# A decoder of two layers: order of loads, splits and bank pairs at the heads of three stages

**Trace summary.** The page is one execution under the profiler, slowest core; times in us unless marked ns, Lnnn a source line. Parts: engine busy times, 40 slices in busy tenths (PEclk is TensorE's granted clock), DMA queues, the critical chain, the costliest instruction groups (busy, mean ns, idle before and its releaser), DMA issues. The chain is left out here.

```text
span 3109.5 us, 46978 instructions
## 1 busy us (share of the span) xinstructions
PE 2713.6 (87%) x17744; PEld 1856.0 (60%) x17744; DVE 1674.5 (54%) x2976; ACT 1408.1 (45%) x2589; POOL 1287.2 (41%) x834
## 2 busy tenths in 40 slices
PE   7999999799599964888885899998999999878993
PEld 5665656465599962454453555664665565447993
DVE  3544444433455544666674567667657657632334
ACT  6867675431144422665553344444434434223441
POOL 3656565401155530111111466656656656302331
PEclk9999999899599986999997899999999999978997
DMA  2000000010387754443321000000000000014663
GB/s 82 1 1 1 1 1 1 23 58 1 103 233 233 234 176 100 93 77 61 78 34 57 11 11 21 11 9 23 8 11 8 17 8 7 11 65 170 214 213 121
DMA packets 156719, 200.95 MB, mean 65 GB/s; under 512 B 29264, under 2 KB 123728, under 8 KB 156496
## 3 DMA queue, kind: packets, MB, share of 16 engines
q1 hardware_dynamic: 146496, 175.61, 20.1%
q0 software_dynamic: 8064, 22.03, 2.4%
q10 hardware_dynamic: 1936, 0.30, 0.1%
HBM read 166.96 MB, written 27.79 MB: 63 GB/s over the span
## 5 line engine op out<-in xcount | busy, mean ns | idle before, releaser
L2586 POOL TENSOR_TENSOR c_es<-c_es,c_E 128x1024 f32<-128x1024 f32 x186 | 443.9, 2386 | 170.8 <-ACT c_E L2691 156.5
L2788 DVE TENSOR_REDUCE c_half_max<-bank 128x2 f32<-128x1024 f32 x256 | 312.9, 1222 | 195.6 <-PE bank L2993 190.1
L1606 ACT ACTIVATE e_hT<-bank,e_b1s 128x256 f32<-128x256 f32 x336 | 159.7, 476 | 344.3 <-PE bank L1633 343.9
L1644 PE MATMUL bank<-e_w2s,e_hT 128*128 128x256 f32 x1344 | 303.5, 379 | 0.0
L2691 ACT ACTIVATE c_E<-bank 128x1024 f32<-128x1024 f32 x256 | 249.2, 1025 | 102.7 <-PE bank L3019 102.7
L1644 PEld LDWEIGHTS bank<-e_w2s,e_hT 128*128 128x128 f32 x1344 | 249.0, 190 | 30.6
L3032 PE MATMUL bank<-c_E,c_V 128*64 128x512 f32 x1024 | 253.5, 617 | 0.0
L1986 POOL TENSOR_TENSOR t_A<-t_keys_r,t_wT 128x512 f32<-128x512 f32 x64 | 65.4, 1054 | 391.0 <-ACT t_wT L2062 391.0
L1714 DVE TENSOR_TENSOR e_w1l<-e_w1s,e_w1h 128x2048 fp32r<-128x2048 f32 x42 | 96.3, 2292 | 242.2 <-ACT e_w1h L1596 242.1
L3019 PE MATMUL bank<-c_q_split,c_k_split 64*128 64x512 f32 x1536 | 220.4, 391 | 0.0
L251 POOL TENSOR_TENSOR a_es<-a_es,a_E 128x1024 f32<-128x1024 f32 x64 | 151.8, 2372 | 141.1 <-ACT a_E L331 136.2
(11 more groups left out here) (370 smaller groups left out, 5810.4 us busy)
## 6 DMA issues: line engine op xcount, KB each, us to landing
e_w1s<-in_dram SPq DMA_DIRECT2D x42, 1024.0 KB
e_w2s<-in_dram SPq DMA_DIRECT2D x42, 1024.0 KB, 6.6
e_row<-in_dram SPq DMA_DIRECT2D x88, 128.0 KB, 5.7
e_fetched<-y_rows SPq DMA_DIRECT2D x16, 512.0 KB, 7.5
t_QS<-t_parts SPq DMA_DIRECT2D x64, 128.0 KB, 4.6
t_KS<-t_parts SPq DMA_DIRECT2D x64, 128.0 KB, 6.0
c_w_raw<-in_dram SPq DMA_DIRECT2D x64, 128.0 KB, 2.3
c_ctx<-in_dram SPq DMA_DIRECT2D x4, 1024.0 KB, 12.7
```

Of the source, the lines that this page charges most:

```text
L1606: act.activation(hT[:, f, :], h_bank(f), ACT.Gelu, bias=b1s[:, u, f:f + 1]).then_inc(hT_ready, 1)
L1644: i = pe.matmul(bank[:, 4 + 2 * u + t, 0:D], hT[:, f, t * P:t * P + P], w2s[:, u, f, :], start=(f == 0), stop=(f == FC - 1))
L2586: pool.tensor_tensor(into, into, chunk, ALU.add).then_inc(es_ready, 1)
L2788: dve.tensor_reduce(half_max[:, u % 4, :], bank[:, 4:6, :], AX.X, ALU.max, negate=True).then_inc(half_ready, 1)
```

**Old kernel.**

| | before |
|---|---|
| median of 3 runs | 3115.76 us (3104.79 to 3126.02) |
| profiled execution | 3111.17 us, span 3109.5 us |
| mean granted clock of TensorE | 0.928 |
| TensorE busy | 2713.6 us (87%) |
| VectorE busy | 1674.5 us (54%) |
| ScalarE busy | 1408.1 us (45%) |
| GpSimd busy | 1287.2 us (41%) |

**Task.**

```python
def _L1_xattn_ref(x, context, ln_gamma, ln_beta, w_q, w_kv, w_out, b_out, gate):
    xn = _layernorm(x, ln_gamma, ln_beta)          # x (4, 512, 256)
    q = (xn @ w_q).reshape(B, SQ, NUM_HEADS, DIM_HEAD)   # 16 heads of 64
    kv = context @ w_kv                            # context (4, 1024, 256)
    k, v = jnp.split(kv, 2, axis=-1)
    ...
    scores = jnp.einsum('bqhd,bkhd->bhqk', q * SCALE, k)
    attn = jax.nn.softmax(scores, axis=-1)
    out = jnp.einsum('bhqk,bkhd->bqhd', attn, v).reshape(B, SQ, INNER)
    out = out @ w_out + b_out
    return out * jnp.tanh(gate[0])

# experts: the router picks two experts for each of 2048 tokens;
# expert e computes gelu(x @ w1[e] + b1[e]) @ w2[e] + b2[e]
```

**Change tried.** Cross attention: the wait for the four small loads (norm's gamma and beta, output bias, gate), the tanh of the gate on ScalarE and the scaled bias on VectorE move behind the first splits; VectorE starts with the statistics of x. GpSimd waits for the scaled bias after its first reciprocal root and not before. The rough units of the first pair of heads alternate between banks 4, 5 and banks 6, 7. Experts, in both layers (one function): SyncE asks for the second block's w2, b1 and vectors only after the rows of the first block have landed and the first w1 has been split, behind the second w1, which waits for these rows too.

```diff
--- before.py
+++ after.py
@@ -1558,11 +1558,13 @@
             sp.wait_ge(slots.experts_known, 1)
             es = [expert(0, 0), expert(0, 1)]
             load_w1(es[0])
-            for u in range(2):
-                load_w2(es[u], u)
-                load_vectors(es[u], u)
+            load_w2(es[0], 0)
+            load_vectors(es[0], 0)
+            sp.wait_ge(x_loaded[0], 16 * BC)
             sp.wait_ge(w1l_ready, 1)
             load_w1(es[1])
+            load_w2(es[1], 1)
+            load_vectors(es[1], 1)
             for n in range(2, NB):
                 pair, u = n // 2, n % 2
                 sp.wait_ge(w1l_ready, n)
@@ -2571,8 +2573,6 @@
         def _(pool):
             pool.memset(nm[:, :, :], 0.0).then_inc(made, 1)
             pool.memset(ones_r[:, :].bitcast(F32), 1.0).then_inc(made, 1)
-            pool.wait_ge(brow_ready, 1)
-
             def add(q, k):
                 pool.wait_ge(e_ready, NS * q + k + 1)
                 if k == 1 and q >= 2:
@@ -2607,6 +2607,7 @@
                                    brow_t[:, None, :].to_broadcast([P, TC, D]), ALU.add).then_inc(xb_ready, 1)
 
             pre.rstd(g, pool, 0)
+            pool.wait_ge(brow_ready, 1)
             for q in range(LAST):
                 b, p = divmod(q, NP)
                 for k in range(1, NS):
@@ -2631,9 +2632,6 @@
             act.dma_start(gam_bet[:, 1, :], ln_beta).then_inc(small_loaded, 16)
             act.dma_start(brow[:, :], b_out.partition_broadcast(P)).then_inc(small_loaded, 16)
             act.dma_start(gt[:, :], gate.partition_broadcast(P)).then_inc(small_loaded, 16)
-            act.wait_ge(small_loaded, 64)
-            act.activation(tg[:, :], gt[:, :], ACT.Tanh).then_inc(tg_ready, 1)
-
             def high_ctx(n):
                 b, kc = divmod(n, KC)
                 act.wait_ge(ctx_loaded, 16 * n + 16)
@@ -2706,6 +2704,8 @@
             high_w(0)
             act.wait_ge(wv_loaded, 16)
             act.activation(wv[:, HI, :, :], V[:, 0:KC, :], ACT.Copy).then_inc(wv_high, 1)
+            act.wait_ge(small_loaded, 64)
+            act.activation(tg[:, :], gt[:, :], ACT.Tanh).then_inc(tg_ready, 1)
             for kc in range(KC):
                 high_x(0, kc)
             high_ctx(1)
@@ -2754,10 +2754,6 @@
 
         @block.vector
         def _(dve):
-            dve.wait_ge(small_loaded, 64)
-            dve.wait_ge(tg_ready, 1)
-            dve.tensor_scalar(brow_t[:, :], brow[:, :], tg[:, 0:1], None, ALU.mult).then_inc(brow_ready, 1)
-
             def low_ctx(n):
                 b, kc = divmod(n, KC)
                 dve.wait_ge(cs_high, n + 1)
@@ -2783,9 +2779,9 @@
                 dve.scalar_tensor_tensor(out=QS[:, q % 2, LO, :], in0=bank[:, 7, :], scalar=DH ** -0.5,
                                          in1=QS[:, q % 2, HI, :].bitcast(F32), op0=ALU.mult, op1=ALU.subtract).then_inc(q_low, 1)
 
-            def half_maxima(q, u):
+            def half_maxima(q, u, at=4):
                 dve.wait_ge(rough_ready, NS * q + u + 1)
-                dve.tensor_reduce(half_max[:, u % 4, :], bank[:, 4:6, :], AX.X, ALU.max, negate=True).then_inc(half_ready, 1)
+                dve.tensor_reduce(half_max[:, u % 4, :], bank[:, at:at + 2, :], AX.X, ALU.max, negate=True).then_inc(half_ready, 1)
 
             def maxima(q, t):
                 dve.wait_ge(half_ready, NS * q + 2 * t + 2)
@@ -2871,12 +2867,15 @@
             for kc in range(KC):
                 low_x(0, kc)
             low_ctx(1)
+            dve.wait_ge(small_loaded, 64)
+            dve.wait_ge(tg_ready, 1)
+            dve.tensor_scalar(brow_t[:, :], brow[:, :], tg[:, 0:1], None, ALU.mult).then_inc(brow_ready, 1)
             low_q(0)
             low_k(0, 0)
             low_k(0, 1)
             dve.wait_ge(made, 2)
             for u in range(NS):
-                half_maxima(0, u)
+                half_maxima(0, u, (4, 6)[u % 2])
                 if u % 2:
                     maxima(0, u // 2)
             low_w(1)
@@ -2981,19 +2980,19 @@
                 m.then_inc(v_ready, 1)
                 taken[at] = (V_ready, 4 * (4 * b + quarter) + s + 1)
 
-            def rough(q, u):
+            def rough(q, u, at=4):
                 t, half = divmod(u, 2)
                 if u == 0:
                     pe.wait_ge(k_high, 2 * q + 2)
                     pe.wait_ge(q_high, q + 1)
-                wait_bank(4)
-                wait_bank(5)
+                wait_bank(at)
+                wait_bank(at + 1)
                 for h in range(2):
                     rows = slice(DH * h, DH * h + DH)
-                    m = pe.matmul(bank[:, 4 + h, :], QS[rows, q % 2, HI, t * P:t * P + P],
+                    m = pe.matmul(bank[:, at + h, :], QS[rows, q % 2, HI, t * P:t * P + P],
                                   KS[rows, q % 2, HI, half * 512:half * 512 + 512], start=True, stop=True)
                 m.then_inc(rough_ready, 1)
-                taken[4] = taken[5] = (half_ready, NS * q + u + 1)
+                taken[at] = taken[at + 1] = (half_ready, NS * q + u + 1)
 
             def turn_maxima(q, k):
                 pe.wait_ge(nm_ready, TC * q + TURNED[k][-1] + 1)
@@ -3077,7 +3076,7 @@
             for u in range(NS):
                 if u % 2 == 0:
                     values(0, 0, u // 2, u // 2)
-                rough(0, u)
+                rough(0, u, (4, 6)[u % 2])
             turn_maxima(0, 0)
             turn_maxima(0, 1)
             project_q(1)
```

**Forecast.** Both layers' stages run in a row on one core, so time won at stage heads is kept unless later loads or TensorE's clock take it back. 5 + 5 + 4.5, about 14 us, gave 3102 us; range 3090 to 3114 us.

**After the run.** Run time went down by 0.68%.

The kernel after takes 3093.39 us (median of 6 runs, 3087.81 to 3100.67) where the kernel before takes 3115.66 us in 6 runs of its own; the ratio is 0.9932 with a 95% interval of 0.991 to 0.9954, so 14 to 28 us less and 21 us at the ratio itself. The forecast was 3102 us.

The account below looks back on a forecast made before the run.

Parts of the forecast that it names:

- Moving the gate's wait gives 5 us, not 10: Cross attention's start: VectorE's 10.21 us wait goes, but ScalarE's value-weight split still precedes the turned x; gain about 5 us.
- Two bank pairs give 5 us net: Cross attention's rough units: with two bank pairs the reductions run beside the values' matmuls; net gain about 5 us.
- 1.3 us off each of four rounds of two units: Rough units: TensorE no longer waits for the maxima of one bank pair, about 1.3 us less in each round.
- 1 us back for turning the maxima: End of the rough units: bank 7 belongs to the last unit, so both turns follow it, 1 us more.
- the clock might stay high: Rough units: more gain if the clock stays high, a unit's matmuls taking 0.80 us late against 0.50; no total given.
- Experts' first rows land earlier, 3 and 1.5 us: Experts' starts: without the second expert's weights loading alongside, first rows land 3 us earlier in layer one, 1.5 in two.
- second-layer term: Second layer's experts' start: with the queue clear, the wait for the first rows shortens by 1.5 us.
- the denser head: Cross attention's head: denser matmuls move a half clock stretch into the long loop, kernel 3122 us; no separate chance given.

**Why the prediction was right, and where its terms were off.**

The kernel became about 21 us faster (14 to 28 us) where 14 us were forecast, in a range of 3090 to 3114 us that holds the 3093.39 us. The main cause of the outcome is that TensorE waits less at the start of cross attention and at the starts of both experts' stages, and the largest piece, 7.4 us, comes from giving the rough scores a second pair of PSUM banks: TensorE no longer waits for the one pair, and its clock does not fall there. The heads account for 18.9 us, by the mean of the profiles without a part against the kernel after: 5.4 us at the start of cross attention (28.3 to 22.9 us from its first load to the first rough unit), 7.4 us in the rough units (25.9 to 18.5 us from first unit to first scores), 3.4 and 2.7 us at the two experts' starts. The remaining 2 us are less than what untouched stages differ by from profile to profile. The forecast of 14 us stands at the low end of the measured interval: its mechanisms held, and the gain of each head was put too small.

**Moving the gate's wait gives 5 us, not 10.** This was the first term, and it is right in size and reason. VectorE's 10.21 us of waiting for the gate went away, but the next limit came at once: the value weights land about 9 us after the stage's first load, and ScalarE takes the turned x only behind their 1.91 us split. With only the gate's wait moved, the first rough unit came 23.4 us after the first load, against 27.4 to 29.7 us in the six profiles that keep the old order (mean 28.3), and ScalarE took the turned x up 11.1 us after the first load, where 11.5 us had been forecast.

**Two bank pairs give 5 us net.** The mechanism was right and the term too small: it is 7.4 us. The prediction took 1.3 us off each of four rounds of two units and 1 us back for turning the maxima, which makes 4.2 us rather than the 5 it said; that the clock might stay high it named without a price. It also read the rows wrongly in one place: TensorE waits for the bank pair once in every two units (1.48 us, then 1.41 or 1.42), not twice; its 1.3 us a round fits the single wait.

What the runs show, in three terms. First, the wait. Where no unit is slow, the rounds of the kernels with one pair take 4.02, 3.96 and 3.67 us (the first, the second and the last); with the third put equal to the second, an estimate, four rounds at full clock would take 15.6 us. With two pairs they take 10.5 us: 5.1 us for the waits, which is what the prediction's four times 1.3 us say. Second, the clock. From first unit to last maximum the six profiles with one pair took 17.0 to 18.8 us, 18.1 in the mean, so 2.5 us more are TensorE's clock. With one pair TensorE is busy for 10.6 to 12.5 us there, the mean granted clock is 0.68 to 0.82, and two to four of the eight units, by profile, are at the lower level (1.2 GHz) with 0.79 us each. With two pairs it is busy for 8.3 of 10.5 us, the granted clock is 1.00 (2.4 GHz), and no unit takes over 0.55 us. An earlier start made no difference: with the gate's wait alone moved the slow units stayed, with the second bank pair alone they were gone. The Trainium skill, "TensorE: Matmul & The Clock Gate", Part 1, says that the gate follows how busy TensorE has been recently. By that rule, the traces agree: the full clock went with waits of at most 0.34 us between these matmuls, and the fall to the lower level with waits of 1.4 to 1.5 us. Third, the turns of the maxima, which now follow the last unit because it holds bank 7. The next projection begins 2.10 us behind the last maximum and not 1.50 us, so this costs 0.6 us where 1 us was said; matmuls at a higher clock behind it give part of that back (7.77 us in the mean from the last maximum to the first scores with one pair, 7.98 us with two).

**Experts' first rows land earlier, 3 and 1.5 us.** Measured 3.4 and 2.7 us, and 6 us in the timed runs of this part alone (ratio 0.9981). The prediction put the lateness of the rows down to the second expert's weights as a whole. It is its w1: with the second w1 waiting for the rows and w2 as early as before, TensorE's wait was 7.49 and 7.05 us; with w2, b1 and vectors late and w1 not waiting, 10.45 and 10.03 us, against 10.94 and 9.84 us before. In the kernel before GpSimd begins to issue the two gathers of the first block at 827.75 and 829.29 us, the second issue takes until 831.84 us, and SyncE issues the w1 at 831.05 us; the DMA engines, 39% busy from 831 to 833 us, are 99% busy from 833 to 835 us, and the rows come at 837.08 us. The Trainium skill, "DMA: Bandwidth & Descriptors", section "Issuing engines are not separate DMA queues", says that transfers of SyncE and GpSimd run on the same 16 engines and interleave; the traces agree, since a load issued by SyncE made a gather that GpSimd had begun to issue 1.8 us earlier land 3.4 us later. The second-layer term was mis-sized (1.5 us said, 2.7 us measured) because the sum gave the second start half the collision of the first without a row for it; the early w2 had indeed left (8% busy from 2799 to 2803 us), but the second w1 filled the engines (103% by the profile at 2809 to 2811 us). Part of the wait that is left may be another one, which the prediction did not see: in both layers of all eight profiles the second gather's issue on GpSimd overlaps VectorE's 2.29 us split of the first w1 and ends 0.8 us after it. It takes 2.34 to 2.55 us, the three issues around it 0.94 to 1.25 us. No run moved the split, so that it holds the issue up is not shown.

**Nothing is given back.** The prediction feared that the denser head would bring a stretch of half clock into the long loop behind it. It did not come: from the first scores to the experts' first load it is 1049.3 us before and 1048.3 us after, and the second blocks of experts do not wait for their later weights: from the turned rows to the end the kernel takes 298.2 us before and 298.4 us after.

**What stays open.** The variant with only the gate's wait moved was timed 9 to 20 us faster (ratio 0.9954, 4 runs), where its head shows 5 us. The same kernel run twice differed by 9 us in one untouched stretch (845.9 and 855.2 us), with TensorE busy for 706.6 and 715.4 us on the same 6412 matmuls, so chance of TensorE's clock can carry it. But six other kernels reached the experts' first load in 799.8 to 810.7 us and the two profiles of the kernel before in 811.6 and 812.0 us, with the same instructions. The single parts, timed, also come to more than the whole: 14, 13 and 6 us by their ratios, against 21 us for all three. No run tells chance from a cause here, and the sizes above are therefore read from the heads in the profiles and not from the timed parts.

**What to carry to other kernels.**

A wait at a stage's head is worth the distance to the next limit, not its own length: look up when the next load lands, and which engine has to handle it before the step that you want earlier. Where TensorE waits for a bank between short matmuls, count a second loss too: if TensorE's clock falls, a unit's two matmuls take 0.79 us instead of 0.49. Hold back large loads that are not yet wanted until a small gather on the critical path has landed; find out by one wait at a time which of them collides.

**What was not expected of the hardware.**

Matmuls with waits of 1.4 to 1.5 us between them, 10.6 to 12.5 us of matmuls in 17.0 to 18.8 us, fell to the lower clock in part, in each of six profiles; the same units with waits of at most 0.34 us did not, in both profiles of them. A 1 MB load issued 1.8 us (second layer: 1.6 us) after GpSimd began to issue a gather of 128 rows of 1 KB made the rows land 3.4 us (2.7 us) later. And untouched stretches of one program can differ by 9 us (845.9 and 855.2 us) from one profiled execution to another, 8.7 us of it TensorE's busy time on the same matmuls, while the long stretch before it repeats to 0.4 us (811.6 and 812.0 us).
